# Two transformer layers in one launch: the opening of the first layer in another order

## The chip, the cores and the metric

The kernel runs on one core of a Trainium2 chip. Its engines are TensorE (PE, with its weight loads PEld), VectorE (DVE), ScalarE (ACT), GpSimd (POOL) and SyncE (SP, which here only issues transfers). The metric is the device time of one launch in microseconds. Three runs of the kernel before gave 996.37 (median), 993.46 and 998.17 us.

## What is computed

The input x is 16 sequences of 256 tokens with 128 features. Two layers follow each other; in each, attention and a mixture of experts read the same normalised tokens, and both are added to x:

```python
x = L0_attn_x                       # (16, 256, 128)
xn = layernorm(x)
x = x + attn0(xn, Wqkv, Wout) + ffn0(xn, wg, W, b)
xn = layernorm(x)
x = x + attn1(xn, Wqkv, bqkv, Wout, bout, Wgate, bgate, pos_bias) + ffn1(xn, ...)
```

attn0 is causal attention with 16 heads of 8 features, its scores clipped to -10..10. ffn0 sends each token to one of 8 experts, of 512 places each, and a token that finds no place gets nothing. attn1 attends to fixed distances back with a bias per distance and a gate, and ffn1 mixes the best two of 8 experts and a shared one.

## The kernel before

**Tiling.** The 4096 tokens are 32 tiles of 128, in 8 groups of 4 tiles (ST = 4, NS = 8), a group being two sequences. Layer 0's attention is a loop of 8 steps (body, s = 0 to 7). Step s handles sequences n = 2s and 2s + 1; each has five units: PE's score(n, i) into PSUM, ACT's exps(n, i) into SBUF, DVE's clip(n, i), and PE's weigh(n, k) with the values. Later parts are the experts of layer 0, layer 1's loop and its experts.

**What a group needs first.** DVE's moments_of takes mean and variance of four tiles. POOL's power(step) takes (var + eps) to the power -0.5 (L474). DVE's normalise refines that with one Newton step and makes scale and shift in five small operations (L654 to L664). ACT's normalise writes the normalised tiles XN (L1238). PE's turn transposes them into PSUM psA (L1481), ACT's turn copies them to XNT (L1232), and PE's project multiplies with the weights for q and k into psA and psB (L1487, L1488).

**Three parts of q and k.** A q or k in f32 is cut into three bf16 parts: ACT copies the high one (hi, L1249, L1254), DVE's split takes the rest (L675), POOL's low makes the middle and the low one (L479, L481). SP's spread(step) writes the parts in copies to scratch in HBM with 12 transfers (L304); load(step) reads qs and ks back with 4 (L321), in all 1.57 MB each way. ACT's project waits until the spread of the group before has landed, since it writes over the same parts.

**Constants.** POOL fills ks with ones (L488), which rows above the 48 read keep, and four value buffers vals with zeros (L491, L492); the semaphore consts counts them. ACT's values_out copies V into vals (L1268) and waits for all of these fills.

**Weights.** The late transfers bring the weights of layer 1 and of layer 0's experts into wraw1, acc and brow. PE transposes them (L1596 to L1609) and ACT copies the result (L1297 to L1315); wt1_done counts the copies, and the first score waits for all of them.

**Routing.** Step 1 multiplies all XNT with the router's weights and takes the best expert; step 2 finds each token's place (places0, slots0). POOL then scatters the tokens to the experts' places with scatter0 (L524). POOL also cuts the tables of position biases for layer 1 in steps 1 and 2 (L504 to L514), from transfers that SP issues in load_table (L334).

**Order.** Every engine runs its own program in the order in which the code is written and stops at semaphore waits. Nothing reorders it. SP has one queue, so a transfer stands behind all that were issued before.

## Time and profile before

| | us |
|---|---|
| median of three runs | 996.37 |
| the profiled execution | 997.4 |
| its span, first to last instruction | 995.3 |
| DVE busy | 594.3 (60%) |
| PE busy | 713.3 (72%) |
| ACT busy | 359.6 (36%) |
| POOL busy | 321.9 (32%) |

The span is 2.1 us shorter than the execution it belongs to. PE's clock was granted at 0.828 of full speed on average. Busy shares are means over stages with different limits, so the stages have to be read apart. A row of a timeline gives start and length in us from the span's start; several equal instructions are merged, with their count; a bracket tells how long the engine idled just before and what ended that.

### The profile page before, as it was taken

Reading aid. Unit: us, or ns where it says so; the run is one execution under the profiler, and the core shown is the slowest. Engines: PE = TensorE matmul, PEld = TensorE weight load, DVE = VectorE, ACT = ScalarE, POOL = GpSimd, SP = SyncE. Lnnn points to the kernel's source line nnn. Section 1 sums busy time; section 2 is a strip of 40 time slices with the busy share of each in tenths; the row PEclk is TensorE's granted clock in tenths of the full one; section 3 lists DMA queues with packets and bytes.
Section 4 is the critical chain, followed back from the end, with each engine's and each line's share of the span. In section 5 each row is a group of like instructions: output and inputs, shape, how many; then the busy total and the mean of one; then the engine's idle time right before and its main releaser. Section 6 shows DMA issues by size and latency. Waiting matters only on the chain.

```text
span 995.3 us, 21770 instructions
## 1 busy us (share of the span) xinstructions
PE 713.3 (72%) x8338; PEld 514.4 (52%) x8338; DVE 594.3 (60%) x1467; ACT 359.6 (36%) x596; POOL 321.9 (32%) x322
## 2 busy tenths in 40 slices
PE   2457547528765677777976767787589999999960
PEld 1235335416642345554654545565358888887640
DVE  3269989807682578887878798889512222221432
ACT  2357426405533043343342424232324333343320
POOL 5233558833154231301010105775000000003775
PEclk8568869959975587777788878788789999999995
DMA  7849927557316631707151416331116666661222
GB/s 194 177 104 211 215 62 172 135 119 170 87 49 128 149 82 33 183 18 176 23 110 36 96 22 133 87 85 45 55 37 192 192 185 191 188 198 54 85 74 72
DMA packets 102781, 114.98 MB, mean 116 GB/s; under 512 B 11998, under 2 KB 89292, under 8 KB 99532
## 3 DMA queue, kind: packets, MB, share of 16 engines
q1 hardware_dynamic: 95276, 97.05, 40.7%
q0 software_dynamic: 7424, 16.79, 5.9%
q8 instruction: 57, 0.93, 0.4%
q14 instruction: 24, 0.20, 0.1%
HBM read 72.47 MB, written 46.18 MB: 119 GB/s over the span
## 4 chain that ended last, share of the span: by engine, by line
PE 28%; DVE 27%; POOL 14%; issue 10%; DMA 10%; ACT 5%; SPq 5%; DVEq 0%; POOLq 0%; ACTq 0%
DVE wide_all L953 6%; POOL tables L628 6%; DMA tables<-in_L_ffn_w 5%; PE psS L1535 4%; PE psN L1964 4%; POOL x_slots L524 4%; DVE wide_all L686 3%; DVE granules L961 3%; PE psS L1769 3%; PE psN L1570 2%; ACT XN L1238 2%; PE psS L1775 2%; DMA qs<-mT 2%; PE psA L1487 2%; SPq L402 1%
## 5 line engine op out<-in xcount | busy, mean ns | idle before, releaser
L1394 ACT ACTIVATE wide_all<-wide_all 128x1024 f32<-128x1024 f32 x80 | 84.5, 1057 | 203.9 <-DVE wide_all L953 192.5
L1535 PE MATMUL psS<-qs,ks 48*64 48x256 bf16 (+7 forms) x2048 | 118.7, 259 | 38.4 <-DVE wide_all L953 28.2
L686 DVE SCALAR_TENSOR_TENSOR wide_all<-wide_all,cap 128x1024 f32<-128x1024 f32 x80 | 110.0, 1391 | 57.9 <-ACT wide_all L1283 57.6
L1535 PEld LDWEIGHTS psS<-qs,ks 48*64 48x64 bf16 (+1 forms) x2048 | 95.6, 120 | 82.7 <-DVE wide_all L953 35.6
L628 POOL DMA_INDIRECT tables<-y_slots,slots_at x64 | 61.4, 959 | 236.4 <-DMA y_slots<-tables 217.2
L961 DVE TENSOR_REDUCE granules<-psS 128x8 f32<-128x512 f32 x160 | 105.9, 685 | 24.5 <-PE psS L1775 23.2
L1570 PE MATMUL psN<-wide_all,vals 128*32 128x192 f32 (+3 forms) x2048 | 106.4, 345 | 13.9 <-DVE wide_all L686 10.4
L1769 PE MATMUL psS<-ks,qs 48*64 48x128 bf16 (+3 forms) x1024 | 74.9, 265 | 48.7 <-DVE granules L961 43.0
L1283 ACT ACTIVATE wide_all<-psS 128x1024 f32<-128x1024 f32 x80 | 80.9, 1022 | 59.8 <-PE psS L1535 58.6
L953 DVE TENSOR_TENSOR wide_all<-psS,tables 128x512 f32<-128x512 f32 (+2 forms) x192 | 86.3, 505 | 26.3 <-PE psS L1535 26.2
L1457 ACT ACTIVATE wide_all<-psS,tables 128x256 f32<-128x256 f32 x160 | 62.8, 474 | 107.0 <-PE psS L1954 54.1
L1570 PEld LDWEIGHTS psN<-wide_all,vals 128*32 128x32 f32 x2048 | 61.5, 122 | 47.2 <-issue 12.2
L479 POOL CAST q_parts<-q_rest 128x512 bf16<-128x512 f32 x16 | 10.7, 667 | 230.9 <-DVE q_rest L672 185.7
L1769 PEld LDWEIGHTS psS<-ks,qs 48*64 48x64 bf16 x1024 | 46.2, 121 | 72.7 <-DVE granules L961 40.3
L1964 PE MATMUL psN<-tables,wide_all 128*128 128x128 f32 x640 | 79.2, 277 | 0.0
L1954 PE MATMUL psS<-tables 128*128 128x256 f32 x320 | 75.6, 380 | 0.9 <-DVE tables L1149 0.9
L1964 PEld LDWEIGHTS psN<-tables,wide_all 128*128 128x128 f32 x640 | 74.5, 192 | 1.2
L605 POOL DMA_INDIRECT x_slots<-XN,slots_at x64 | 61.5, 961 | 19.4 <-issue 19.4
L1954 PEld LDWEIGHTS psS<-tables 128*128 128x128 f32 x320 | 57.8, 190 | 7.4 <-DVE tables L1149 1.2
L1775 PE MATMUL psS<-tables,two_ident 128*64 128x256 bf16 (+2 forms) x768 | 57.8, 263 | 0.0
L1162 DVE COPY tables<-psN 128x256 f32<-128x256 f32 x40 | 17.0, 424 | 58.8 <-PE psN L1964 58.8
L474 POOL TENSOR_TENSOR rstd<-var_eps,minus_half 128x4 f32<-128x4 f32 x16 | 19.5, 1221 | 98.4 <-DVE var_eps L649 98.3
(239 smaller groups left out, 1072.7 us busy)
## 6 DMA issues: line engine op xcount, KB each, us to landing
tables<-in_L_ffn_w SPq DMA_DIRECT2D x80, 256.0 KB, 2.9
qs<-scr_q SPq DMA_DIRECT2D x32, 384.0 KB, 6.2
ks<-scr_k SPq DMA_DIRECT2D x32, 384.0 KB, 9.5
scr_q<-q_parts SPq DMA_DIRECT2D x32, 192.0 KB
scr_k<-k_parts SPq DMA_DIRECT2D x32, 192.0 KB
tables<-x_slots SPq DMA_DIRECT2D x40, 128.0 KB, 2.2
y_slots<-tables SPq DMA_DIRECT2D x40, 128.0 KB, 2.9
scr_q<-q_parts SPq DMA_DIRECT2D x32, 128.0 KB
```

The costliest lines, as they stand in the source:

```text
L628: pool.indirect_dma_start(picked[:, t, k, :], None, y_slots, bass.IndirectOffsetOnAxis(ap=slots_at[:, k, t:t + 1], axis=0))\
L686: dve.scalar_tensor_tensor(out=to, in0=to, scalar=CLIP_LO, in1=top, op0=ALU.max, op1=ALU.min).then_inc(clipped, 1)
L953: last = dve.tensor_tensor(to[:, :, at:at + width], psS[1][:, :, at:at + width], key_table[:, p0:p0 + 3:2, 0:width], ALU.add)
L961: dve.tensor_reduce(out=granules[:, 16 * i + 8 * w:16 * i + 8 * (w + 1)], in_=psS[0][:, w, :].rearrange("p (g c) -> p g c", c=BLK), axis=A ...
L1283: act.activation(probs[i].rearrange("p (a c) -> p a c", a=2), psS[(UNITS * n + i) % 2][:], ACT.Exp, scale=SCALE).then_inc(exp_done, 1)
L1394: act.activation(probs[i], probs[i], ACT.Exp).then_inc(exp_done, 1)
L1535: last = pe.matmul(ps[r:r + BLK, w, at:at + width], kb[r:r + rows, p, t0 + BLK * b:t0 + BLK * (b + 1)], qb[r:r + rows, p, t0 + BLK * b:t0 ...
L1570: last = pe.matmul(psN[u][VW * g:VW * (g + 1), to:to + width], vals[n % VB][:, b, p, :], probs[i][:, from_:from_ + width], start=(k == 0 a ...
L1769: pe.matmul(psS[0][r:r + BLK, w, at:at + width], qb[r:r + HROWS, p, t0 + BLK * b:t0 + BLK * (b + 1)], kb[r:r + HROWS, p, t0:t0 + width], s ...
L1775: last = pe.matmul(psS[0][BLK * h2:BLK * (h2 + 1), w, at:at + width], two_ident[:], query_parts[:, h2, p, T - width:T], start=False, stop= ...
L1954: pe.matmul(psS[u][:, c // 2, c % 2 * SLOTS:(c % 2 + 1) * SLOTS], block_bufs["w1", u][:, c * P:(c + 1) * P], block_bufs["xT", u], start=Tr ...
L1964: last = pe.matmul(psN[u][:, t * D:(t + 1) * D], wide[u][:, c * SLOTS + t * P:c * SLOTS + (t + 1) * P], block_bufs["w2", u][:, c * D:(c + ...
```

## The change

The opening and the first two steps of layer 0 are rearranged; no arithmetic changes.

- X comes in four pieces: groups 0, 1, 2 to 3 (semaphore x_rest), and, issued by SP only behind load(0), groups 4 to 7 (x_last). Before, groups 2 to 7 were one transfer ahead of the late weights.
- Powers and Newton steps are done once for each of GROUPS: group 0, group 1, groups 2 and 3 together (8 columns), groups 4 to 7 together (16 columns). Statistics stay one group at a time.
- POOL fills ks and the first two vals before and after power(1), ahead of low(0), and the last two vals behind power(2). values_out waits only for the buffers of its own step.
- PE transposes the late weights right behind turn(1); project(1) follows the weights, and turn(2) moves ahead of the first score. turn(5) and turn(6) move into step 1; ACT's normalise(6) and its copies follow.
- spread issues the high parts of q and k first, then the rest.

The core of the diff:

```diff
+GROUPS = (range(0, 1), range(1, 2), range(2, 4), range(4, NS))
...
+        def group_of(step):
+            if step >= NS:
+                return len(GROUPS) + step - NS
+            return [step in group for group in GROUPS].index(True)
...
-            sp.dma_start(X[:, 2 * ST:NT, :], x_tiles[:, 2 * ST:NT, :]).then_inc(x_last, 16)
+            sp.dma_start(X[:, 2 * ST:4 * ST, :], x_tiles[:, 2 * ST:4 * ST, :]).then_inc(x_rest, 16)
...
             def spread(step):
-                for w, scr, n in (("q", scr_q, 0), ("k", scr_k, 1)):
-                    for i, (done, count) in enumerate(((hi_done, 2 * step + n + 1), (mid_done, 2 * step + n + 1), (lo_done, 2 * step + n + 1))):
+                for n, i in ((0, 0), (1, 0), (0, 1), (0, 2), (1, 1), (1, 2)):
+                    w, scr, done = "qk"[n], (scr_q, scr_k)[n], (hi_done, mid_done, lo_done)[i]
...
             load(0)
+            sp.dma_start(X[:, 4 * ST:NT, :], x_tiles[:, 4 * ST:NT, :]).then_inc(x_last, 16)
             spread(1)
...
             power(0)
+            constant_rows(0)
             power(1)
+            constant_rows(1).then_inc(consts, 1)
+            clear_values(0)
+            clear_values(1).then_inc(consts, 1)
             low(0)
-            for u in range(2):
-                last = pool.memset(ks[u][:].rearrange("p a t -> p (a t)").bitcast(F32), TWO_ONES)
-            last.then_inc(consts, 1)
-            for u in range(VB):
...
+            power(2)
+            clear_values(2)
+            clear_values(3).then_inc(consts, 1)
             low(1)
-            power(2)
...
                 if s == 0:
-                    for step in range(3, 6):
-                        power(step)
                     low(2)
-                    power(6)
-                    power(7)
+                    power(4)
...
             split(0)
-            split(1)
-            dve.wait_ge(x_last, 16)
+            dve.wait_ge(x_rest, 16)
             moments_of(2)
-            normalise(2)
+            moments_of(3)
...
+            normalise(2)
+            split(1)
...
                 if s == 0:
-                    moments_of(3)
-                    normalise(3)
+                    dve.wait_ge(x_last, 16)
+                    moments_of(4)
...
                     else:
-                        act.wait_ge(consts, 6)
+                        act.wait_ge(consts, 6 + n // 2)

```

Line numbers of the changed kernel in the rows below are its own: L1503 is turn, L1509 and L1510 project, L1557 score, L1617 to L1629 the weight transposes.

PE in the opening, from turn(1) to the first score product, before:

```order
L1481 MATMUL psA<-ident,XN 128x128 x4
L1487 MATMUL psA<-XNT,wT 128x512
L1488 MATMUL psB<-XNT,wT 128x512
L1596 MATMUL psA<-ident,acc 128x128 x4
L1600 MATMUL psB<-ident,acc 128x128 x4
L1604 MATMUL psA<-ident,routes 128x128 x4
L1607 MATMUL psB<-ident,routes 128x128
L1609 MATMUL psB<-ident,eg 128x40
L1535 MATMUL psS<-qs,ks 64x256 x4
```

and in the changed kernel:

```order
L1503 MATMUL psA<-ident,XN 128x128 x4
L1617 MATMUL psA<-ident,acc 128x128 x4
L1620 MATMUL psB<-ident,acc 128x128 x4
L1624 MATMUL psA<-ident,routes 128x128 x4
L1627 MATMUL psB<-ident,routes 128x128
L1629 MATMUL psB<-ident,eg 128x40
L1509 MATMUL psA<-XNT,wT 128x512
L1510 MATMUL psB<-XNT,wT 128x512
L1503 MATMUL psA<-ident,XN 128x128 x4
L1557 MATMUL psS<-qs,ks 64x256 x4
```

The weight transposes moved ahead of project(1), and turn(2) came in ahead of the score.

POOL from its first power to the fill of the first values, before (ks and vals are the constant fills, q_parts and k_parts the parts of low):

```order
L474 TENSOR_TENSOR rstd<-var_eps,minus_half 128x4 x2
L479 CAST q_parts<-q_rest 128x512
L481 TENSOR_TENSOR q_parts<-q_rest,q_parts 128x512
L479 CAST k_parts<-k_rest 128x512
L481 TENSOR_TENSOR k_parts<-k_rest,k_parts 128x512
L488 MEMSET ks 128x2048 x2
L491 MEMSET vals 128x32x16
```

and in the changed kernel:

```order
L489 TENSOR_TENSOR rstd<-var_eps,minus_half 128x4
L500 MEMSET ks 128x2048
L489 TENSOR_TENSOR rstd<-var_eps,minus_half 128x4
L500 MEMSET ks 128x2048
L504 MEMSET vals 128x32x16
L505 MEMSET vals 128x32x14
L504 MEMSET vals 128x32x16
L505 MEMSET vals 128x32x14
L494 CAST q_parts<-q_rest 128x512
```

The fills of ks and of two vals moved ahead of low(0).

ACT from exps(1,0) of step 0 to the hi copy of step 1 in the changed kernel (L1304 is exps, L1259 normalise, L1252 turn):

```order
L1304 ACTIVATE wide_all<-psS 128x1024 x3
L1259 ACTIVATE XN<-X,shift,rstd 128x128 x4
L1304 ACTIVATE wide_all<-psS 128x1024
L1289 ACTIVATE vals<-psA 64x32x8 x2
L1289 ACTIVATE vals<-psB 64x32x8 x2
L1304 ACTIVATE wide_all<-psS 128x1024
L1252 ACTIVATE XNT<-psA 128x512
L1259 ACTIVATE XN<-X,shift,rstd 128x128 x4
L1304 ACTIVATE wide_all<-psS 128x1024 x2
L1259 ACTIVATE XN<-X,shift,rstd 128x128 x4
L1304 ACTIVATE wide_all<-psS 128x1024
L1259 ACTIVATE XN<-X,shift,rstd 128x128 x4
```

The first L1259 row is normalise(4), the others 5, 6 and 7; before, 3 and 4 stood in the first three units of step 0, 5 and 6 in its second half and 7 in step 1.

## Rows read from the trace of the kernel before

**Rows 1.** Busy time by stretch: length, busy time per engine, clock, DMA share, GB/s.

```profile
44.00:83.33 39.33, 21.95 (x274) 15.13 (x274) 25.49 (x86) 20.83 (x36) 11.76 (x9) 0.67 0.59 125
83.33:113.16 29.83, 20.36 (x325) 13.60 (x325) 28.04 (x32) 15.34 (x23) 18.29 (x9) 0.90 0.97 219
...
750.00:850.00 100.00, 95.02 (x628) 82.54 (x627) 24.31 (x73) 37.67 (x98) 0.00 (x0) 1.00 0.65 189
```

**Rows 2.** Timeline of PE: start, length, engine, line, operation, out<-in, count, idle before.

```profile
27.88 1.12 PE L1481 MATMUL psA<-ident,XN 128*128 128x128 f32 x4 [10.28 <-ACT vals L1268]
29.78 2.05 PE L1487 MATMUL psA<-XNT,wT 128*128 128x512 f32 x2 [0.78 <-ACT XNT L1232]
...
33.39 1.09 PE L1596 MATMUL psA<-ident,acc 128*128 128x128 f32 x4
...
41.25 1.12 PE L1604 MATMUL psA<-ident,routes 128*128 128x128 f32 x4 [5.48 <-ACT w0T L1297]
...
43.98 1.06 PE L1535 MATMUL psS<-qs,ks 48*64 48x256 bf16 x12 [1.14 <-ACT bqkg L1315]
...
83.33 1.06 PE L1535 MATMUL psS<-qs,ks 48*64 48x256 bf16 x12
...
113.16 1.06 PE L1535 MATMUL psS<-qs,ks 48*64 48x256 bf16 x12
```

**Rows 3.** Timeline of ACT.

```profile
15.78 1.64 ACT L1238 ACTIVATE XN<-X,shift,rstd 128x128 f32<-128x128 f32 x4
27.06 0.77 ACT L1268 ACTIVATE vals<-psA 64x256 f32<-64x256 f32 x2 [9.65 <-POOL vals L492]
...
39.07 1.65 ACT L1238 ACTIVATE XN<-X,shift,rstd 128x128 f32<-128x128 f32 x4 [4.91 <-DVE shift L664]
...
45.08 1.02 ACT L1283 ACTIVATE wide_all<-psS 128x1024 f32<-128x1024 f32 x1 [1.15 <-PE psS L1535]
...
50.95 1.65 ACT L1238 ACTIVATE XN<-X,shift,rstd 128x128 f32<-128x128 f32 x4 [4.23 <-DVE shift L664]
...
93.89 1.02 ACT L1283 ACTIVATE wide_all<-psS 128x1024 f32<-128x1024 f32 x1
```

**Rows 4.** Timeline of POOL.

```profile
9.60 1.01 POOL L474 TENSOR_TENSOR rstd<-var_eps,minus_half 128x4 f32<-128x4 f32 x1 [2.47 <-DVE var_eps L649]
...
19.90 3.55 POOL L488 MEMSET ks<- 128x2048 f32 x2
...
104.74 4.91 POOL L512 TENSOR_TENSOR tables<-tables 128x2048 f32<-128x2048 f32 x1
```

**Rows 5.** Timeline of DVE: one clip, then two clips, then one.

```profile
46.20 1.22 DVE L686 SCALAR_TENSOR_TENSOR wide_all<-wide_all,cap 128x1024 f32<-128x1024 f32 x1 [6.45 <-ACT wide_all L1283]
...
103.31 7.43 DVE L686 SCALAR_TENSOR_TENSOR wide_all<-wide_all,cap 128x1024 f32<-128x1024 f32 x2
...
131.93 4.89 DVE L686 SCALAR_TENSOR_TENSOR wide_all<-wide_all,cap 128x1024 f32<-128x1024 f32 x1 [2.85 <-ACT wide_all L1283]
```

**Rows 6.** Timeline of SP's queue: issues of transfers.

```profile
4.99 4.39 SPq L278 DMA_DIRECT2D routes<-in_L_attn_Wqkv  x1
...
24.87 0.80 SPq L321 DMA_DIRECT2D qs<-scr_q  x2
...
41.88 0.78 SPq L321 DMA_DIRECT2D qs<-scr_q  x2
...
77.29 2.77 SPq L334 DMA_DIRECT2D tables<-scr_line  x4
```

**Rows 7.** Transfers issued in 0:60 (X), 24:27 and 78:83 (ks): KB, us to landing.

```profile
X<-in_L_attn_x SPq DMA_DIRECT2D x1, 0.5 KB, 9.2
...
ks<-scr_k SPq DMA_DIRECT2D x2, 384.0 KB, 9.0
...
ks<-scr_k SPq DMA_DIRECT2D x2, 384.0 KB, 16.8
```

**Rows 8.** The chain that ended last, 120:160: start, length, operation.

```profile
148.65 1.21 POOL x_slots L524
```

More of the change, by code:

```diff
@@ L1292, in _ @@
             turn(1)
-            project(1, False)
-            normalise(2)
             act.wait_ge(wt1_ps, 1)
@@ L1315, in _ @@
             act.activation(bqkg[:, 2:3], psB[:, P + nb + 2:P + nb + 3], ACT.Copy, scale=0.5).then_inc(wt1_done, 1)
+            project(1, False)
+            turn(2)
             def body(s, first, last):
@@ L1611, in _ @@
             pe.wait_ge(wt1_done, WT1)
+            project(1)
+            pe.wait_ge(rest_done, 3)
+            turn(2)
             pe.wait_ge(ones_done, 1)
```

158 lines of the change are left out of this document (82 added, 76 removed).

## The prediction

> **What bounds the kernel now.** I read the span by stages first. The change touches only the code of the opening and of the first two steps of layer 0. The step that ends the opening starts at 43.98 us, with the first score product [rows 2]; the next steps start at 83.33 and 113.16. So the opening takes 43.98 us, step 0 takes 39.35 and step 1 takes 29.83, though each step holds the same ten score units. In step 0 no engine is full: PE 21.95, DVE 25.49, ACT 20.83 of 39.33 us [rows 1]. In step 1 DVE has 28.04 of 29.83. What bounds the first 83 us is therefore a chain of waits, not an engine.
>
> The rows of each engine give the links of the opening.
> - POOL does its second power at 9.60, then waits for the first split, and fills ks and vals only from 19.90 [rows 4]. ACT may copy V only when the last fill is in: it starts at 27.06 after 9.65 us of idling [rows 3].
> - PE therefore turns tile group 1 at 27.88, projects it at 29.78, and turns the first weights at 33.39 [rows 2].
> - The third group of weights waits 5.48 us for ACT, until 41.25, since ACT stands before normalise(2) until 39.07, for a shift that DVE makes late [rows 2, 3].
> - The score starts 1.14 us behind the last weight copy, at 43.98. The data it also needs, load(0), was issued from 24.87 and landed 9.0 us behind the issue of ks at 25.7, near 34.9 [rows 6, 7]. It had been there for 9 us.
>
> In step 0 the exps follow at 45.08, then ACT idles 4.23 us for the shift of tile group 3 and starts normalise(3) at 50.95 [rows 3]: clip, statistics, POOL's power, five small DVE operations and four normalisations stand in one row before the second exps can start.
>
> What comes behind is paid in relative time. From 148.65 the chain that ended last runs through POOL's scatters [rows 8], which start when the routing of step 2 is done, so a head start held at step 2 moves the rest of the kernel as a block. Nothing later has a fixed date.
>
> **Part by part: the opening.** Up to the second power all stays. POOL now fills ks0 between the two powers: 3.55 us for two, so 1.8 for one [rows 4], in a gap that ends at 9.60. The second ks and two vals follow, 1.8 and 2.0 us, done near 14.4, before the first split at 16.3. This costs nothing, as POOL idles there; without that cover it would push the spread by its 5.6 us. ACT ends normalise(1) at 15.78 + 1.64 = 17.4 [rows 3] and goes straight to the V copies (1.5 us), to 18.9.
> - PE turns group 1 at 18.3, ACT copies it, 20.0. The eight weight transposes follow at once. They need the 11 late transfers; 0.5 MB of X instead of 1.5 MB is ahead of them, and the issue that blocked SP's queue for 4.39 us at 4.99 [rows 6] should be shorter.
> - normalise(2) now lies between the weight copies. DVE is free at 16.9, does the statistics of groups 2 and 3 (about 1.5 us each), and at 20.0 POOL starts the power. Power of 8 columns isn't in the trace: 4 columns take 1.01 [rows 4], so 1.0 to 2.0; I take 1.5, between the two, as no row says how it grows. Five small operations of 0.2 us, then 1.65 of ACT from 22.6. The remaining weight copies end 1.5 us later, at 25.9.
> - project(1) is behind the weights now: 3.6 us (29.78 to 33.39 [rows 2]), to 29.6. Then turn(2), which was in step 0, and all that PE wants is there at 31.4.
> - load(0) is then last. Its issue ends up 0.7 us earlier, since the first spread can start when the first hi copy is there and not at the end of a blocked queue: landing 34.2. **The first score moves from 43.98 to 34.2: 9.8 us.** Had the blocked queue not been shorter, 9.1; were load(0) not last, 12.
>
> **Step 0.** From t = 34.2, with the slow matmul times of before. Score 1.06 and exps 1.02 [rows 2, 3] end at 36.3, normalise(3) follows without a wait (its shift came from the joint group), exps 1 ends at 38.9. turn(3) and the third score take 1.1 each, exps 2 and 3 end near 42.1. On DVE the clip (1.22 [rows 5]) ends at 37.5; then it waits for the second half of X, now 1.05 MB behind load(0). The 1.57 MB of before (24 tiles of 64 KB, whatever the KB field of the row says) landed 9.2 us after issue [rows 7], so 1.05 MB takes up to 6.1 us; starting as load(0) ends, it lands at 38 to 40. That wait holds the second clip, and behind it the first weigh on PE, by at most 2 us; I take 1, inside the next numbers.
> - weigh(0,0) and project(2) take 1.9 and 3.2 us, from 41 to 46.2. ACT's copy of q also waits for spread(1), which must now queue behind that megabyte: it moves 1.57 MB, in 7 to 10 us from 39, so 46 to 49. I take 46, because in the trace of before the same spread was done at 41.88, 9.3 us after it could start [rows 6], with its issue and not its bytes as the limit.
> - score 4 and its exps end at 48.2, the next two exps at 50.8. POOL's power of 16 columns comes behind low(2), from 50.3: between 1.0 and 4.2 us (four times 1.05); I take 1.6. The five small ones end at 52.9, and here ACT and DVE both wait about 2 us: this is the new wait, normalise(4). Behind ACT's are exps(1,2), the V copies, exps(1,3), turn(4): 58.8. PE adds the score, the output product and starts step 1 at 60.5.
>
> **Step 0 takes 26.3 instead of 39.35: 13.0 us less.** Of the five powers with their rows of small operations that stood in it one is left; turn 2 went ahead of it, normalisation 6 and turn 5 behind it.
>
> **Step 1** gets longer. ACT's work between exps(2,0) and exps(2,4), which starts at 93.89 [rows 3], was 8 us in 9.5; one normalisation (1.65) and one turn copy (0.6) come on top, and PE's turns 5, 6 and 7 alternate with ACT's copies through one PSUM bank. Laid out in order, with either level of matmul times, it is 2.8 to 5.7 us more. I take 4.0.
>
> **Sum:** 9.8 + 13.0 - 4.0 = 18.8 us. The profiled execution took 997.4 with a span of 995.3, so 978.6; the median of the runs is 1.03 us lower, 996.37, so 977.6.
>
> **A rule against the change.** In the rows, one clip that takes 1.22 alone took 4.89, and two took 7.43 where 2.4 would do, while POOL's subtraction on the tables (4.91) ran beside them [rows 4, 5]. The rule on this, in the Trainium skill, "SBUF — State Buffer", section "SBUF: two separate sides": DVE operations with two SBUF inputs and GpSimd operations that read SBUF lock each other out for a whole instruction. By that rule the clear fills (they read nothing) are free, and the trace agrees as far as it goes: fills and statistics stand side by side there. But by the same rule a later start of the tables' second split would put it over the routing operations of step 2. That is rival B.
>
> **The rivals.**
> - A: the transfers become the bound. From 24 us on the queue never empties: load(0), X, spread(1), load(1), weights, spread(2), tables, load(2). My times put load(1) at 56.2 against 60.5 and load(2) at 90 against 94.4, the start of step 2, some 4 us to spare each. Before, load(2) was in place 16.8 us after its issue behind 77.29, near 98.8 [rows 6, 7]. If the queue is no earlier than that, step 2 cannot start before 98.8 instead of 113.16: a gain of 14.4; with X's megabyte in front (up to 6.1) 8.3. So 983 to 989. For it: the slack is smaller than my errors. Against it: spread(2) is ready 20 us earlier.
> - B: port locks move. The second table load waits for the crowded queue, so POOL's three table operations (about 9 us) could fall wholly on DVE's chain to the slots. Today two of the stalls cost 5.0 and 3.7; the second could become 8: 4 us lost, 982. The first could also fall on free time: 5 us won, 973.
> - C: the clock. In step 0 the granted clock was 0.67, in step 1 0.90 [rows 1]. With denser work step 0 may run at the higher level: with rival B's good side 4 to 10 us more, 968 to 974.
> - D: slower than before. The stretch from 750 to 850 runs PE 95.02 of 100 us at clock 1.00 [rows 1]. If another rhythm left it at a mean below 0.80, it would take 95 x (1/0.80 - 1) = 24 us more, 5 more than is won: 1002. Only there does it decide. For it: earlier stages do run at 0.67 to 0.90. Against it: that stretch holds the same instructions in the same order.
> - E: no change. The head start would have to be lost at one place before 148; as above even a wholly fixed load(2) leaves 8. It needs A and B's worst together: 992.
>
> **How the numbers follow.** The forecast, gains of 15 to 23 us (974 to 982), has 0.50. A and B's bad side have 0.29, C with B's good side 0.14, E 0.04, D 0.03. The range leaves out D, E and the far ends: 967 to 988. A measurement can tell about 0.5%, 5 us. Faster by more than that: 0.93; within: 0.04; slower: 0.03.
>
> **What would show it.** V copies right behind normalise(1), near 17.4; weights done near 26; the first score at 34 with PE waiting for a transfer and not for ACT; DVE waiting up to 2 us for the last part of X; step 1 at 60 to 61, step 2 at 94, the first scatter near 130 instead of 148.65. The power of 16 columns under 2 us. I am wrong if the score waits for weights, if step 1 or 2 starts with a wait for qs and ks, or if the distance between the two traces changes much behind 150 us.

## The result, and the profile after

The changed kernel took 980.68 us (median of four runs, 978.73 to 985.16), beside 996.01 us for the kernel before in the same comparison. The ratio is 0.9853, 95% interval 0.9812 to 0.9895, so it is faster by 15.3 us, with 10.5 to 18.7 us as what the interval allows. A second set of six runs on another occasion gave 983.54 us, ratio 0.9871 (0.9844 to 0.9898). Single runs of one kernel spread by about 3 us to either side, so differences of stages are read from traces below, and only differences of whole times over some 4 us are taken as real. The profiled execution took 978.73 us with a span of 977.0.

Where the head start is won and lost, at the points that the prediction named, in us from the start of the span:

| point | before | after | earlier by | predicted after |
|---|---|---|---|---|
| first score | 43.98 | 38.38 | 5.6 | 34.2 |
| step 1 starts | 83.33 | 66.70 | 16.6 | 60.5 |
| step 2 starts | 113.16 | 98.44 | 14.7 | 94.4 |
| first scatter | 148.65 | 136.12 | 12.5 | near 130 |
| first gather | 282.18 | 267.34 | 14.8 | |
| last power of layer 1 | 466.63 | 451.73 | 14.9 | |
| span | 995.3 | 977.0 | 18.3 | |

The busy time by stretch of the changed kernel (step 0, step 1, 100 us of the experts of layer 1), columns as in [rows 1]:

```profile
38.38:66.70 28.32, 20.86 (x264) 15.08 (x264) 20.71 (x58) 17.13 (x29) 8.27 (x5) 0.62 0.93 232
66.70:98.44 31.74, 23.45 (x329) 14.82 (x328) 24.56 (x27) 18.29 (x29) 17.82 (x8) 0.81 0.86 200
736.00:836.00 100.00, 95.12 (x634) 83.07 (x633) 24.30 (x72) 37.59 (x96) 0.00 (x0) 1.00 0.65 190
```

Step 0 is 28.32 us long instead of 39.35, step 1 31.74 instead of 29.83 [rows 1], and the experts' stretch is as it was: 95.12 of 100 us at clock 1.00.

Timeline of PE, after, which answers to [rows 2]:

```profile
29.66 2.08 PE L1509 MATMUL psA<-XNT,wT 128*128 128x512 f32 x2 [3.45 <-ACT bqkg L1335]
...
38.38 1.91 PE L1557 MATMUL psS<-qs,ks 48*64 48x256 bf16 x24 [4.06 <-DMA ks<-scr_k]
...
66.70 1.06 PE L1557 MATMUL psS<-qs,ks 48*64 48x256 bf16 x12
...
91.05 0.63 PE L1557 MATMUL psS<-qs,ks 48*64 48x192 bf16 x7 [5.32 <-issue]
...
98.44 0.63 PE L1557 MATMUL psS<-qs,ks 48*64 48x256 bf16 x12
```

The first score waits for load(0), not for the weights, as forecast. At 91.05 there is a gap that the kernel before had only as 1.40 us: PE stands still for 5.32 us in the middle of a score product and waits for nothing that the profile shows.

Timeline of ACT, after [rows 3]:

```profile
17.07 1.63 ACT L1259 ACTIVATE XN<-X,shift,rstd 128x128 f32<-128x128 f32 x4
20.14 0.77 ACT L1289 ACTIVATE vals<-psA 64x256 f32<-64x256 f32 x2 [1.44 <-PE psA L1517]
...
59.46 1.65 ACT L1259 ACTIVATE XN<-X,shift,rstd 128x128 f32<-128x128 f32 x4 [6.50 <-DVE shift L688]
```

The V copies start at 20.14 instead of 27.06 and wait for PE, no longer for fills. The new wait of normalise(4) is there, but it is 6.50 us long and not 2.

Timelines of POOL and of DVE, after [rows 4, 5]:

```profile
6.93 1.79 POOL L500 MEMSET ks<- 128x2048 f32 x1
...
11.60 1.80 POOL L500 MEMSET ks<- 128x2048 f32 x1
...
13.80 0.47 POOL L505 MEMSET vals<- 128x448 f32 x1
...
23.15 1.64 POOL L489 TENSOR_TENSOR rstd<-var_eps,minus_half 128x8 f32<-128x8 f32 x1
...
54.49 3.89 POOL L489 TENSOR_TENSOR rstd<-var_eps,minus_half 128x16 f32<-128x16 f32 x1
...
79.47 0.61 POOL L494 CAST q_parts<-q_rest 128x512 bf16<-128x512 f32 x1 [21.09 <-DVE q_rest L699]
...
89.98 4.92 POOL L535 TENSOR_TENSOR tables<-tables 128x2048 f32<-128x2048 f32 x1
...
117.19 1.89 POOL L533 CAST tables<-tables 128x2048 bf16<-128x2048 f32 x1 [2.51 <-DMA tables<-scr_line]
```

```profile
7.39 1.36 DVE L682 TENSOR_SCALAR newton<-newton 128x4 f32<-128x4 f32 x1
...
12.07 2.23 DVE L682 TENSOR_SCALAR newton<-newton 128x4 f32<-128x4 f32 x1
...
58.41 0.17 DVE L678 TENSOR_TENSOR newton<-rstd 128x16 f32<-128x16 f32 x1 [2.80 <-POOL rstd L489]
```

Here is what the prediction missed: the third small operation of the refinement, L682, takes 1.36 and 2.23 us, where the same form without a fill beside it takes 0.17. Each time it ends 0.03 us behind a fill: the first behind that of ks (7.39 + 1.36 = 8.75 and 6.93 + 1.79 = 8.72), the second behind the third of five fills in a row, at 14.30 (the ks fill of 11.60, and two of vals, the second from 13.80 to 14.27). The chain of waits has it, and has load(0) and the power of 16 columns:

```profile
12.07 2.24 DVE newton L682
...
27.94 10.31 DMA ks<-scr_k
...
54.53 3.86 POOL rstd L489
```

SP's queue of issues, after [rows 6]:

```profile
4.42 0.58 SPq L290 DMA_DIRECT2D routes<-in_L_attn_Wqkv  x1
...
26.63 0.81 SPq L333 DMA_DIRECT2D qs<-scr_q  x2
...
32.46 6.01 SPq L316 DMA_DIRECT2D scr_q<-q_parts  x2
```

The chain names the later of the two transfers of ks, which landed 10.31 us behind its issue. The issue that blocked for 4.39 us takes 0.58, but a new one blocks for 6.01 behind X's second half. The transfers issued in 26:29, for [rows 7], with the time to landing last:

```profile
ks<-scr_k SPq DMA_DIRECT2D x2, 384.0 KB, 9.4
X<-in_L_attn_x SPq DMA_DIRECT2D x1, 0.5 KB, 13.0
```

X was complete at 28.57 + 13.0 = 41.6, and DVE, which took its statistics from 41.67, did not wait.

### The profile page after: what moved, and what is told of

Read it like the earlier page. It is cut to its first block, busy times and chain, and to the rows that moved or that the text cites. A ratio compares the mean times of both kernels' runs of the same rounds, so it can differ in the third digit from the quotient of the medians.

```text
span 977.0 us, 21738 instructions
## 1 busy us (share of the span) xinstructions
PE 717.7 (73%) x8338; PEld 516.9 (53%) x8338; DVE 591.0 (60%) x1443; ACT 359.7 (37%) x596; POOL 318.4 (33%) x318
## 3 DMA queue, kind: packets, MB, share of 16 engines
q1 hardware_dynamic: 96060, 97.05, 40.6%
## 4 chain that ended last, share of the span: by engine, by line
PE 30%; DVE 25%; POOL 14%; issue 10%; DMA 10%; SPq 6%; ACT 5%; DVEq 0%; POOLq 0%; ACTq 0%
DVE wide_all L973 6%; POOL tables L648 6%; PE psS L1557 5%; DMA tables<-in_L_ffn_w 4%; PE psN L1988 4%; POOL x_slots L547 4%; DVE granules L981 3%; PE psN L1592 3%; PE psS L1793 3%; PE psS L1799 2%; DMA qs<-mT 2%; PE psA L1509 2%; ACT XN L1259 2%; PE psS L1978 1%; SPq L415 1%
## 5 line engine op out<-in xcount | busy, mean ns | idle before, releaser
L1557 PE MATMUL psS<-qs,ks 48*64 48x256 bf16 (+7 forms) x2048 | 119.7, 261 | 46.7 <-DVE wide_all L973 28.7
L1557 PEld LDWEIGHTS psS<-qs,ks 48*64 48x64 bf16 (+1 forms) x2048 | 96.6, 122 | 91.4 <-issue 37.6
L710 DVE SCALAR_TENSOR_TENSOR wide_all<-wide_all,cap 128x1024 f32<-128x1024 f32 x80 | 107.5, 1357 | 57.2 <-ACT wide_all L1304 57.1
L1304 ACT ACTIVATE wide_all<-psS 128x1024 f32<-128x1024 f32 x80 | 81.0, 1022 | 64.8 <-PE psS L1557 63.6
L625 POOL DMA_INDIRECT x_slots<-XN,slots_at x64 | 61.6, 962 | 19.4 <-issue 19.4
L547 POOL DMA_INDIRECT x_slots<-XN,slots_at x32 | 39.7, 1241 | 19.2 <-issue 19.2
```

Source lines behind the costliest of these rows:

```text
L547: pool.indirect_dma_start(x_slots, bass.IndirectOffsetOnAxis(ap=slots0_at[:, t:t + 1], axis=0), XN[:, t, :], None).then_inc(slots0_in, 16)
L710: dve.scalar_tensor_tensor(out=to, in0=to, scalar=CLIP_LO, in1=top, op0=ALU.max, op1=ALU.min).then_inc(clipped, 1)
L1304: act.activation(probs[i].rearrange("p (a c) -> p a c", a=2), psS[(UNITS * n + i) % 2][:], ACT.Exp, scale=SCALE).then_inc(exp_done, 1)
L1557: last = pe.matmul(ps[r:r + BLK, w, at:at + width], kb[r:r + rows, p, t0 + BLK * b:t0 + BLK * (b + 1)], qb[r:r + rows, p, t0 + BLK * b:t0 ...
```

## The experiments

Each is an edit of the changed kernel. "Median" is of whole times. The kernel before had 996.08 beside the fills out of the way, the two inputs, the fills late and the five groups; 995.58 beside the weights late, X early, the slot fills later and the first run of two edits together; 995.91 beside the rest.

### Are the fills really free?

**Fills out of the refinement's way.** The same work on POOL, with each fill where DVE does no small one-input operation of the chain.

```diff
+            constant_rows(0)
             power(0)
-            constant_rows(0)
+            pool.wait_ge(normal_at, 1)
+            clear_values(0)
             power(1)
+            pool.wait_ge(normal_at, 2)
             constant_rows(1).then_inc(consts, 1)
-            clear_values(0)
```

> Against the changed kernel only POOL's fills move: the first fill of ks goes ahead of the first power, and the others wait until the scale and shift of the tile group are made (normal_at). Theory 1 (the fills hold up DVE's third Newton operation, which took 1.36 and 2.23 us in the changed kernel and 0.17 before): both take 0.17 again, the first score moves from 38.4 to about 35.1, and the time falls by about 3.3 us. Theory 2 (the operation was late for another reason, such as code loading): both keep about 1.4 and 2.2, and the time stays. Theory 3 (the first score is set by transfers in any case): the operations are short but the score stays at 38.4.

DVE and PE in this kernel:

```profile
7.31 0.17 DVE L684 TENSOR_SCALAR newton<-newton 128x4 f32<-128x4 f32 x1
...
35.53 1.91 PE L1559 MATMUL psS<-qs,ks 48*64 48x256 bf16 x24 [5.07 <-DMA ks<-scr_k]
```

The operation is back at 0.17 both times, the first score is at 35.53 and step 1 at 63.38: 2.9 and 3.3 us earlier. At step 2 (97.20) 1.2 of them are left, for a reason that the part on step 1 gives, and at the first scatter (134.03) 2.1. Median 979.91, ratio 0.9842 (0.9801 to 0.9883): beside 980.68 it is not seen in the whole time.

**The same operation with two inputs.** The fills stay where the change put them; L682 becomes an operation that reads a second tile.

```diff
...
-                dve.tensor_scalar(newton[:, tiles], newton[:, tiles], -0.5, 1.5, ALU.mult, ALU.add)
+                dve.scalar_tensor_tensor(out=newton[:, tiles], in0=newton[:, tiles], scalar=-0.5,
+                                         in1=three_halves[:, tiles], op0=ALU.mult, op1=ALU.add)
```

> Against the changed kernel only the form of DVE's third Newton operation differs: a SCALAR_TENSOR_TENSOR with a tile of 1.5 in place of a TENSOR_SCALAR with two constants; the fills stay where they are. If it is a lock between POOL's fills and the one-input form alone, the operation takes under 0.3 us both times and the score comes 3.3 us earlier, as in the run with the fills moved. If the fills hold up any DVE operation, or the cause is something else, 1.4 and 2.2 us stay and the time with them.

```profile
7.63 0.16 DVE L683 SCALAR_TENSOR_TENSOR newton<-newton,three_halves 128x4 f32<-128x4 f32 x1
```

This ran from 7.63 while POOL's fill ran from 7.17 for 1.79, and it took 0.16; so did the second, at 11.11, inside the fill from 10.63. So it is the form with one input that a fill locks out, not DVE as a whole. First score at 36.24. Its median, 984.60 (ratio 0.9892, 0.9855 to 0.9930), doesn't follow; theory and trace asked for less time, not more. The trace has step 2 1.4 us ahead of the changed kernel's, and what it lost comes behind 450 us, where the granted clock of its profiled run was low (0.819 over the span). With the spread of single runs I can't make more of it.

**Fills late again.** They stand behind low(0), as before the change.

```diff
             power(0)
+            power(1)
+            low(0)
             constant_rows(0)
-            power(1)
             constant_rows(1).then_inc(consts, 1)
             clear_values(0)
             clear_values(1).then_inc(consts, 1)
-            low(0)
```

> Against the changed kernel the fills of ks and of the first two vals go back behind the low parts of step 0, all else stays. The operations on DVE are short again (0.17), the V copies wait for POOL until about 25.6 instead of 20.1, and the chain over the weights puts the first score near 39.9 instead of 38.4: 1.5 us more in all. That would say that the move of the fills is worth only that much. If the fills cost nothing where they are now, putting them back costs the 5 us that the V copies lose, at the first score too (43).

The first score came at 37.73, not at 39.9, and without a wait for a transfer: PE's own row (weights, project(1), turn(2)) ends last now, but 0.65 us before load(0) let the changed kernel start. Step 1 at 66.00, median 979.67 (ratio 0.9848, 0.9807 to 0.9889). Moving the fills forward is therefore worth nothing as it stands: what it takes from the V copies it gives back through the locked operation. Placed clear of it, as in the first experiment, it is worth 2.2 us at the first score (35.53 for 37.73).

Nor are the fills free in this place. Another small one-input operation, L672, which takes 0.17 alone, stood here behind the end of low(0), both fills of ks and one of vals:

```profile
19.14 4.51 DVE L672 TENSOR_SCALAR var_eps<-moments 128x8 f32<-128x8 f32 x1
```

It was not on the way to the first score: normalise(2) started on ACT at 30.44 without a wait.

### Which part of the opening gave the 5.6 us?

**Weights late again.** project(1) stands ahead of the weight transposes, on PE and on ACT.

```diff
             turn(1)
+            project(1, False)
...
-            project(1, False)
             turn(2)
...
             values_read(2)
+            project(1)

             pe.wait_ge(late_in, 16 * LATE)
-            pe.wait_ge(xnT_done, 2)
+            pe.wait_ge(rest_done, 3)
...
             pe.wait_ge(wt1_done, WT1)
-            project(1)
-            pe.wait_ge(rest_done, 3)
             turn(2)
```

> PE projects tile group 1 ahead of the weight transposes again, and the transposes of the third group wait for the second normalisation, as before; the rest is as in the changed kernel. Theory 1 (the order of weights and normalisations on PE and ACT was a large part of what the opening won): the weights end 3 to 5 us later than 29.4, then the score waits for them and not for load(0), and starts at 40 to 42 instead of 38.38; step 1 moves by the same 2 to 4 us, from 66.70 to about 69.5; time 981 to 985. Theory 2 (load(0) covers it): score at 38.4 to 39, step 1 within 1 us, time 978 to 982.

```profile
33.70 1.12 PE L1503 MATMUL psA<-ident,XN 128*128 128x128 f32 x4 [2.17 <-ACT bqkg L1336]
38.52 1.81 PE L1557 MATMUL psS<-qs,ks 48*64 48x256 bf16 x20 [3.70 <-DMA ks<-scr_k]
```

The weights end 4 us later (33.65 for 29.61), and the first score starts at 38.52 all the same, since load(0) comes last. Step 1 at 67.34. Median 981.54 (0.9856, 0.9813 to 0.9898). Theory 2 held, for the half of the old order that this edit brings back. The other half is not in it, against what was expected above: the wait for rest_done is for DVE's splits of q and k, and ACT's normalise(2) stays behind the copies of the first two groups, so that PE's third group, at 29.94, waits for nothing. In the kernel before normalise(2) stood ahead of those copies and held that group for 5.48 us [rows 2, 3].

```profile
30.14 0.60 ACT L1319 ACTIVATE w0T<-psB 128x512 f32<-128x512 f32 x1 [0.26 <-PE psB L1622]
30.64 1.63 ACT L1259 ACTIVATE XN<-X,shift,rstd 128x128 f32<-128x128 f32 x4
```

**X early again.** The second half of X is issued ahead of the late weights, as before.

```diff
             sp.dma_start(X[:, 2 * ST:4 * ST, :], x_tiles[:, 2 * ST:4 * ST, :]).then_inc(x_rest, 16)
+            sp.dma_start(X[:, 4 * ST:NT, :], x_tiles[:, 4 * ST:NT, :]).then_inc(x_last, 16)
...
             load(0)
-            sp.dma_start(X[:, 4 * ST:NT, :], x_tiles[:, 4 * ST:NT, :]).then_inc(x_last, 16)
             spread(1)
```

> The second half of X is loaded ahead of the late weights again, as before; nothing else differs from the changed kernel. Theory 1 (SP's queue and the bytes in front set the opening): SP's issue at about 5 us blocks for 4 us instead of 0.58, the first spread is issued no earlier than in the changed kernel, the weights for the transposes land later, and the first score comes 0.5 to 2 us behind 38.38; load(0) has an empty queue behind it, spread(1)'s issue isn't blocked for 6.01 us and load(1) goes out about 6 us earlier than 47.77. Step 1 stays within 1.5 us of 66.70, since nothing waits for load(1). Theory 2 (the place of X's second half is worth nothing): first score and step 1 within 0.5 us of 38.38 and 66.70. Time 978 to 983 in both.

Rows of SP in this kernel:

```profile
5.55 4.22 SPq L291 DMA_DIRECT2D routes<-in_L_attn_Wqkv  x1
...
15.43 1.30 SPq L317 DMA_DIRECT2D scr_q<-q_parts  x2
...
42.52 0.77 SPq L334 DMA_DIRECT2D qs<-scr_q  x2
```

The block of 4 us is back, and it holds nothing: the first spread goes out at 15.43, in the changed kernel at 15.49, because it waits for hi. In exchange load(1) is issued 5.3 us earlier, which nothing uses. First score 38.74, step 1 66.58, median 980.79 (0.9847, 0.9817 to 0.9877). Theory 2 held: X's place is worth nothing in either direction.

**Spread in the old order** (all of q, then all of k).

```diff
-                for n, i in ((0, 0), (1, 0), (0, 1), (0, 2), (1, 1), (1, 2)):
+                for n, i in ((0, 0), (0, 1), (0, 2), (1, 0), (1, 1), (1, 2)):
```

> Only the order in which the three parts of q and k are spread is as before: all of q, then all of k. Theory 1 (the order is worth little, as the third part of k is last in both): first score within 0.7 us of 38.38, step 1 within 1 us of 66.70, median within 2 us of the changed kernel's. Theory 2 (the first part of k went out earlier with the new order and drew load(0) forward): the queue is held by the parts of q that POOL makes late, ks lands 1 to 2.5 us later, first score at 39.5 to 41, and step 1 at 67.5 to 69.

```profile
15.47 7.95 SPq L316 DMA_DIRECT2D scr_q<-q_parts  x6
23.47 3.86 SPq L316 DMA_DIRECT2D scr_k<-k_parts  x6
28.80 0.81 SPq L333 DMA_DIRECT2D qs<-scr_q  x2
```

load(0) goes out at 28.80 instead of 26.63, and the score starts at 40.22: 1.8 us later than in the first trace of the changed kernel, 0.9 later than in its second, where it was 39.35. Step 1 is at 68.14. The mechanism is theory 2's; in whole time nothing shows (median 983.06, beside 983.54 of the changed kernel in the same comparison).

Undone one by one, then, the fills, the place of project(1) and X put the first score at 37.73, 38.52 and 38.74, although the whole change had brought 5.6 us. Five traces of kernels with the changed opening have it at 38.08 to 39.41, so none of the three is a loss. Each hides behind another: in the kernel before, V copies, weights and normalise(2) stood in one row [rows 2, 3], and the change had only to get that row below load(0), which now sets the start. This is read from the traces: no run undoes two of the moves together, and none puts normalise(2) back ahead of the weight copies.

### What is step 0 made of?

**Five groups.** The last group of statistics, tile groups 4 to 7, becomes two of 8 columns.

```diff
-GROUPS = (range(0, 1), range(1, 2), range(2, 4), range(4, NS))
+GROUPS = (range(0, 1), range(1, 2), range(2, 4), range(4, 6), range(6, NS))
...
                 if s == 0:
+                    power(4)
                     low(2)
-                    power(4)
+                    power(6)
...
                 if s == 0:
+                    normalise(4)
                     moments_of(7)
...
-                if s == 0:
-                    normalise(4)
...
+                if s == 0:
+                    normalise(6)
```

> Against the changed kernel the last group of four (16 columns, one power of 3.89 us that starts behind the parts of step 2) becomes two groups of two: the power for tile groups 4 and 5 is taken by POOL ahead of those parts, when it idles, the one for 6 and 7 behind them. Theory 1 (the joint power is what step 0 waits for): ACT's wait of 6.50 us before normalise(4) falls under 1 us, step 1 starts 5 us earlier, near 62, and the time falls by about 5. Theory 2 (the transfers bound steps 1 and 2): the wait goes but qs and ks of step 1 or 2 are late, and under 2 us arrive at the end. An 8-column power takes about 1.6.

```profile
45.38 2.55 POOL L489 TENSOR_TENSOR rstd<-var_eps,minus_half 128x8 f32<-128x8 f32 x1 [10.28 <-DVE var_eps L673]
...
53.53 2.54 POOL L489 TENSOR_TENSOR rstd<-var_eps,minus_half 128x8 f32<-128x8 f32 x1 [0.46 <-DVE var_eps L673]
```

ACT's normalise(4) starts at 52.16 with no wait. Step 0 shrinks from 28.32 to 24.83 us and step 1 starts at 62.91, 3.8 us earlier, from a score that starts at the same time (38.08). Of that, 2.4 us are left at step 2 and 2.7 at the first scatter. Median 982.31 (0.9871, 0.9833 to 0.9909): in the whole time this is not seen. No run undoes the joint statistics themselves or the place of turn(2), so the 11.0 us that step 0 lost are credited to the change as a whole, not to one of its parts.

### Where do head starts go in step 1?

**Slot fills later.** Two fills of x_slots are issued a step later, so that none stands beside load(2) while PE has its gap.

```diff
                 if s + 2 < NS:
                     spread(s + 2)
+                if s == 2:
+                    fill_slots(B * T // 2, B * T // 2)
...
-                if s < 2:
-                    fill_slots(s * B * T // 2, B * T // 2)
                 if s == 1:
+                    fill_slots(0, B * T // 2)
                     sp.wait_ge(table_step, 4)
```

> The two big fills of the slot list are issued one step later, so that no fill stands beside load(2) in step 1. In the changed kernel PE stands still for 5.32 us inside the score product of 91.05 with no wait of its own, while its code is fetched beside load(2) and a fill. Theory 1 (the code's fetch queues behind those bytes, the fill's among them): the gap shrinks to under 2 us, spread(3)'s issue is blocked for less than 9.33 us, the second tables land earlier and POOL's wait of 2.51 us for them goes; step 2 starts at 97 to 98.4 instead of 98.44, since POOL's table subtraction holds DVE there in any case, and the first scatter comes at 133.5 to 135 instead of 136.12; time 978 to 981. Theory 2 (load(2) alone is the cause, or the gap is no queue at all): the gap stays at 4 to 7 us and the first scatter within 1 us of 136.

```profile
93.05 4.91 POOL L536 TENSOR_TENSOR tables<-tables 128x2048 f32<-128x2048 f32 x1
117.91 1.88 POOL L534 CAST tables<-tables 128x2048 bf16<-128x2048 f32 x1
```

```profile
100.31 1.22 PE L1602 MATMUL psA<-wT,heads 128*128 128x128 f32 x4 [7.79 <-DVE acc L829]
```

PE's gap is gone, spread(3)'s issue blocks for 3.61 instead of 9.33 us, and POOL doesn't wait for the tables any more. But PE waits 7.79 us for DVE instead, low(3) starts 3.1 us later, step 2 starts at 101.46, 3 us later than in the changed kernel, and the first scatter is at 136.83. Median 983.76 (0.9872, 0.9836 to 0.9908). What theory 1 says of the gap held; its gain did not come.

The reason is in POOL's rows. From the cast of low(3) (79.47 in the changed kernel) to the subtraction on the tables (89.98) POOL works for 10.5 us without a pause, the subtraction takes 4.9, and one of DVE's clips is locked out until it ends. Behind that clip stand DVE's transposes of PE's router products, PE's output product and step 2:

| kernel | low(3) | subtraction ends | step 2 | behind the end | PE's gap | DVE waits for router products |
|---|---|---|---|---|---|---|
| before | 94.22 | 109.65 | 113.16 | 3.51 | 1.40 | none |
| five groups | 77.10 | 92.53 | 96.05 | 3.52 | none | none |
| two edits together | 75.93 | 91.35 | 94.86 | 3.51 | 0.31 | none |
| the same, second trace | 75.57 | 90.99 | 94.50 | 3.51 | none | none |
| fills late | 80.00 | 95.43 | 98.94 | 3.51 | none | none |
| X early | 80.66 | 96.08 | 99.60 | 3.52 | none | none |
| slot fills later | 82.53 | 97.96 | 101.46 | 3.50 | none | none |
| old spread order | 80.90 | 96.33 | 99.84 | 3.51 | 0.88 | none |
| weights late | 79.70 | 95.14 | 98.66 | 3.52 | 3.67 | none |
| changed | 79.47 | 94.90 | 98.44 | 3.54 | 5.32 | 0.45 |
| changed, second trace | 80.29 | 95.72 | 99.60 | 3.88 | 6.14 | 0.79 |
| delay | 80.21 | 95.64 | 99.31 | 3.67 | 5.86 | 0.58 |
| two inputs | 77.48 | 92.91 | 97.05 | 4.14 | 6.37 | 1.04 |
| fills out of the way | 76.15 | 91.58 | 97.20 | 5.62 | 6.95 | 2.53 |

So up to a gap of 3.67 us PE's pause lies beside a wait that is there anyway. In the five traces with a longer one DVE comes out of the lock first and waits for PE, whose router products stand behind the gap. In the changed kernel the chain that ended last runs through the gap and these products, and not through POOL's subtraction:

```profile
85.73 5.32 issue
...
95.25 1.11 PE psB L1526 x8
```

Its cost is read from DVE, first in the changed kernel, then with the fills out of the way:

```profile
96.43 0.72 DVE L828 STREAM_TRANSPOSE acc<-psA 128x512 f32<-128x512 f32 x1 [0.45 <-PE psB L1526]
```

```profile
95.19 0.72 DVE L830 STREAM_TRANSPOSE acc<-psA 128x512 f32<-128x512 f32 x1 [2.53 <-PE psB L1528]
```

The start of step 2 hides a part of this wait: behind the gap PE's output product took 0.71 us, and 1.22 in the traces where PE had waited for DVE (2.51 us and more) just before it. In the changed kernel the lock and the row behind the gap end nearly together, and the gap costs under 1 us: DVE waits 0.45 us, and 0.34 more for ACT before its next clip. With the fills out of the way it takes 2.1 us (5.62 for 3.54) from a head start that was still 3.3 us at the end of the subtraction.

And step 1 is as long as the way to low(3), which starts 10.9 us behind the step's start in the kernel before, 12.8 in the changed one and 15.6 in the one with later slot fills, where PE's matmuls in 72:78 ran at a granted clock of 0.67 against 1.00.

### Fills and groups together

> Fills after the chain's small operations and five groups of statistics together. Alone they brought the first score 2.85 us and step 1 3.3 us forward, and step 1 3.8 us forward. Theory 1 (the two add up to step 1, then the transfers and POOL's table operations hold step 2): score at 35.5, step 1 at 59.5 to 60.5, which are the prediction's 34.2 and 60.5 but for one term; step 2 at 94 to 96, first scatter at 132 to 133.5, so 3 us of the 6.5 kept; time 975 to 980. Theory 2 (nothing holds them): step 2 at 91.5 to 92.5 and first scatter near 130, time 971 to 975.

First score 35.37, step 1 61.73, step 2 94.86, first scatter 131.16; median 979.86 (0.9844, 0.9793 to 0.9894). Theory 1 up to there, with more kept than it said, but the whole time hardly moved (980.68 in the changed kernel's first runs), and from the first gather (261.52, 5.8 us ahead) to the last power of layer 1 (452.14) the trace lost all of it. Either the rest doesn't move as a block, or that was chance. Three kernels were run beside each other, six times or more each, to tell it apart.

**The changed kernel again.**

> The changed kernel once more, unchanged, as the measure for the other kernels of this comparison: the runs so far spread over 978.7 to 985.2 us. Both theories: median 979 to 983, first scatter at 134.5 to 137.5, and 184 to 188 us from the first gather to the last power of layer 1, which took 184.4 in the changed kernel's first trace and up to 190.6 in the variants' traces.

Median 983.54 (lowest 980.52, highest 986.45). From gather (268.47) to last power (455.64) it took 187.2 us, 2.8 more than in its first trace, with no head start to lose.

**Fills and groups together again.**

> Fills behind the chain's small operations and five groups of statistics, a second time, in the same comparison as the changed kernel itself. In its first trace the head start over the changed kernel was 5.0 us at the first scatter, 5.8 at the first gather, and -0.4 at the last power of layer 1. Theory 1 (the rest moves as a block, and that loss was chance): the median is 4 to 6 us below that of the changed kernel run beside it, near 975. Theory 2 (layer 1's attention gives an earlier start back, by the granted clock): the median is within 2 us of the changed kernel's, and the trace again loses 3 to 6 us between gather and last power.

PE in this kernel:

```profile
35.64 1.91 PE L1561 MATMUL psS<-qs,ks 48*64 48x256 bf16 x24 [5.11 <-DMA ks<-scr_k]
93.35 1.22 PE L1605 MATMUL psA<-wT,heads 128*128 128x128 f32 x4 [7.79 <-DVE acc L831]
```

Median 978.00 (lowest 975.10, highest 981.00), 5.5 us below the changed kernel beside it, ratio to the kernel before 0.9825 (0.9798 to 0.9852). Over both occasions, ten runs of each, the medians are 978.8 and 982.4, so 3.7 us apart. Step 1 at 59.91, step 2 at 94.50, first scatter 131.37, gather 262.44, last power 450.34, span 975.6. From gather to last power it took 187.9 us, beside 187.2 in the changed kernel.

**A pure delay behind the change.** Two powers that nothing reads, ahead of the first scatter.

```diff
                     pool.wait_ge(spare_in, 32)
+                    for i in range(2):
+                        pool.tensor_tensor(idle[:, 16 * i:16 * i + 16], cap[:, 0:16], minus_half[:, 0:16], ALU.pow)
```

> The changed kernel with two more powers of 16 columns on POOL, which nothing reads, ahead of the first scatter: 5 to 8 us of pure delay at about 136 us, behind all that the change touches. Theory 1 (what is behind moves as a block): the first gather and the end come 5 to 8 us later, median 985 to 989. Theory 2 (the granted clock gives a head start or a delay back in layer 1's attention): the first gather comes 5 to 8 us later, the end at most 3 us later, median 979 to 984.

```profile
135.23 6.52 POOL L548 TENSOR_TENSOR idle<-cap,minus_half 128x16 f32<-128x16 f32 x2 [9.26 <-DVE slots_at L876]
141.94 1.21 POOL L550 DMA_INDIRECT x_slots<-XN,slots_at  x1 [0.20 <-issue]
```

The first scatter now starts 6.95 us behind the end of slots_at (134.99) instead of 1.03, a delay of 5.9 us. The median over twelve runs is 991.95, 8.4 us more than the changed kernel's. The profiled execution was the slowest of the twelve, so its rows are used only as far as the last power: the first gather is at 274.50, 6.0 later than in the second trace of the changed kernel, the last power at 462.28, 6.6 later. Theory 2 is out: nothing of the delay is given back. The whole time grew by more than the 5 to 8 us of theory 1, and twelve runs that spread over 15.4 us don't say whether the block moves by exactly the delay. The loss in the first trace of the two edits together did not come again, and nothing but chance is needed for it: this stretch took 184.4, 187.2, 187.9 and 190.6 us in four traces.

## Why the prediction was right, and where not

The time is inside the forecast, 980.68 for 977.6, a gain of 15.3 us for 18.8. The sum behind it missed in all three terms: 14.7 us at step 2 for 18.8. The opening gave 4.2 us less and step 0 2.0 less; step 1 took 2.1 less than its 4.0, which was luck, as the forecast had not seen what sets that step.

A row of DVE in the kernel before bears on the first point:

```profile
32.55 0.69 DVE L675 TENSOR_TENSOR q_rest<-psA,q_parts 128x512 f32<-128x512 f32 x1 [15.69 <-ACT q_parts L1249]
```

- **"This costs nothing, as POOL idles there."** This step failed. The fills lengthened the refinement by 1.19 + 2.06 = 3.25 us, by an operation of 0.17 us that the work on the chain needs and that a fill locks out. The prediction asked whether POOL had time, and not what DVE does in that time. The support that it names, fills and statistics side by side in the trace of before, is not there: POOL's fills ran from 19.90 to 26.97, and DVE stood still from 16.86 to 32.55 (the row above). It named the rule on locks by half only: what it quoted, two-input DVE operations against GpSimd operations that read, is borne out by the run with the two-input form (0.16 us beside a fill). The other half stands in the Trainium skill, "SBUF — State Buffer", section "Who interferes with whom": a one-input operation such as tensor_scalar can run in a 2-port mode, and in such a mode it contends with GpSimd. By that half the clear fills are not free, and the traces agree: 1.36 and 2.23 us beside a fill, 0.17 clear of it.
- **Opening, 9.8 us: 5.6 measured.** The order of the links was right: load(0) is last, PE waits 4.06 us for it and not for ACT. Its issue came at 26.63 and not near 24.2 (24.87 - 0.7), for the lock. With the fills out of the way it goes out at 23.84, so the 0.7 us are there, and 1.0 in fact; behind the lock they are lost, as the run with X early shows, where a queue blocked for 4.22 us held nothing. That kernel's score is at 35.53, 1.3 from the forecast. What is left is in the landing: the forecast took 9.0 us, the median of the two transfers of ks, but the score waits for the later one, which took 10.25 us there and 10.31 in the changed kernel.
- **X's megabyte holds DVE up to 2 us: not at all.** It landed at 41.6 as DVE came to it.
- **Power of 8 columns 1.5 us: 1.64. Power of 16 columns 1.6 us: 3.89.** This is the term that was mis-sized, with both ends known (1.0 to 4.2). 4 and 8 columns took 1.01 and 1.64, so the time grows with the columns, and grows again where DVE's two-input clips stand beside it: 8 columns took 2.55 there. 16 columns took 3.26 (each of the two in the delay run) and 3.89, always with clips beside them; on the line of the first two they would take 2.9 alone, an estimate. ACT's new wait was 6.50 and not 2 us. Of these 4.5 us the power's length is 2.3; for the rest ACT came sooner, with its exps done at 52.97, 14.6 us behind the first score for 16.6. So step 0 is only 2.0 us longer than forecast, 28.32 for 26.3. Two powers of 8 columns remove the wait: 24.83 us.
- **Step 1 gets longer by 4.0: by 1.9.** The forecast summed ACT's and PE's work. What sets the step is POOL's row from low(3) to the end of the tables' subtraction, 15.4 us, and 3.5 behind it, or PE's gap where that ends later. Only the way to low(3) grew, by 1.9 us.
- **Rival A, transfers become the bound: no.** load(2) landed 16.9 us behind its issue at 72.83, near 89.7, and step 2 started at 98.44 for DVE's sake. (The 983 to 989 of this rival start from the profiled 997.4; from the median they are 982 to 988.) **Rival B, port locks: a part of it.** POOL waits 2.51 us at 117.19 for the second tables, and the way from step 2 to the first scatter grew from 35.5 to 37.7 us. In the kernels where that wait isn't there (X early, slot fills later, fills late) it is 35.6, 35.4 and 35.4. It does not reach the end: at the first gather the lead is 14.8 us again.
- **Rival C: no.** The granted clock was 0.62 in step 0 and 0.81 in step 1, where the kernel before had 0.67 and 0.90 [rows 1].
- **Rival D: no,** the experts' stretch is unchanged. **Rival E: no,** the head start was kept. The 3.4 us that the span gained behind the last power of layer 1, beyond the head start, need no cause but chance: the second trace of the changed kernel, with a first scatter 0.7 later, has a span 6.9 us longer.
- **"Moves the rest as a block": held,** as far as the noise lets one see: beyond the scatter of 184.4 to 190.6 us between first gather and last power, no run gives back a delay or a head start.

Two misses, the lock (2.9 us at the first score) and some 3.5 us of waiting for the large power, separate the timetable forecast (34.2, 60.5, 94.4, near 130) from the measured one; with both mended it reads 35.64, 59.91, 94.50, 131.37. That it then meets the forecast so well is in part luck again: it starts 1.4 us late, and its step 0, now without the 2 us of wait that the forecast still had in it, is 24.3 us long for 26.3. This version has the lowest median of those tried, 978.0 us.

The cause of PE's gap of 5.32 us stays open. In the changed kernel a packet of the instruction queue moves in 88:89, among the last of load(2) and of a slot fill, and PE goes on at 91.05. The traces fall into two sets by the time of that packet: where it moves at 86 to 90 us (the changed kernel twice and with the delay, fills out of the way, two-input form, weights late) there is a gap of 3.67 to 6.95 us; where it moves at 77 to 85 (the other six kernels) there is none above 0.9. Five of these six have the slot fill where it was, so the fill alone is not the cause. Where there is a gap at all, PE goes on 2.6 to 3.7 us behind the start of the microsecond in which the packet moves, and the kernel before fits too (packet in 99:100, gap of 1.40 us until 101.68). That PE waits for its code behind other transfers fits all of them and is argued, not shown.

## What to carry to other kernels

Before work is put into an engine's idle time, list what the engine that shares a port with it does at that time, down to operations of 0.2 us, if these stand on the chain. Batching small work (16 columns in one power instead of four times 4) saves rows of small operations, but makes its last user wait for the whole; price it by the size it will have, and keep the batch below the slack of who waits. And before single parts of a rearrangement are credited, undo each alone: here three of them were each worth nothing at the first score, since a fourth thing set the start. A pause of one engine is free only while another's wait covers it: the same gap of PE cost under 1 us in one kernel and 2.1 in another, where the rest had become faster.

## What the hardware showed that was not expected

- A memset of 128x2048 f32 on POOL, which reads nothing, holds a one-input DVE operation on 128x4 values until its end (1.36 us). The waiting operation need not get in at the next change of fills: it stood behind three of five in a row (2.23 us), and in the run with late fills one on 128x8 values stood behind the end of another operation and three fills (4.51 us). The two-input form is untouched (0.16).
- Two powers of 16 columns took 6.52 us beside three clips that kept their 1.2 us each (3.60 for three, at 134.91): in that meeting POOL gave way, whereas a subtraction of 4.92 us on the tables holds clips in every trace.
- PE can stand still for 3.67 to 6.95 us in the middle of a row of matmuls with no wait of its own, in six of the thirteen traces with the change, always at the same place of the code. The profile shows packets of an instruction queue on the same DMA engines as the data.
